# Delta rule: another order of the work inside a software-pipelined round

### What is the reference?

```python
def _L3_attn_ref(hidden_states, qkv_w, z_w, b_w, a_w, conv_w, dt_bias, A_log, norm_w, out_w):
    mixed = jnp.einsum('bth,ch->btc', hidden_states, qkv_w)
    # causal depthwise convolution with 4 taps, then split in q, k, v
    z = jnp.einsum('bth,vh->btv', hidden_states, z_w).reshape(b_, t_, H, DV)
    beta = jax.nn.sigmoid(bb)
    alpha = jnp.exp(-jnp.exp(A_log) * jax.nn.softplus(aa + dt_bias))
    def step(S, inp):
        q_t, k_t, v_t, beta_t, alpha_t = inp
        S = S * alpha_t[..., None, None]
        kv = jnp.einsum('bhk,bhkv->bhv', k_t, S)
        S = S + jnp.einsum('bhk,bhv->bhkv', k_t, (v_t - kv) * beta_t[..., None])
        return (S, jnp.einsum('bhk,bhkv->bhv', q_t, S))
    _, o = lax.scan(step, S0, (qt, kt, vt, bt, at))
    o = o * lax.rsqrt(jnp.mean(jnp.square(o), -1, keepdims=True) + EPS) * norm_w
    o = o * (z * jax.nn.sigmoid(z))
    return jnp.einsum('btv,hv->bth', o.reshape(b_, t_, VAL_DIM), out_w)
# in the stack:
x = _layernorm(x + _L3_attn_ref(x, ...), axis=-1)
```

### What was edited?

The window begins at another place of the pipeline: at the old round's `to_state(old, 0)` where it began at `from_state(old, 2)`. All of the work is the same; every engine's list is another. On TensorE the K projection now stands between Newton steps 1 and 2, `transpose_v` is one window later, between `measure(mid, 1)` and `double(mid, 1)`, and `transpose_k` behind `double(new, 0)`. On GpSimd `decay_kq` is two windows later in name, behind the next round's `start_inverse`. On VectorE the taps of V stand behind the gate, `decayed_scores` between them. On Sync the decay rows are loaded ahead of the product rows. The layer norm that follows (`join_up`) is placed in the two windows in which no new round comes.

```diff
--- before.py
+++ after.py
@@ -2361,16 +2357,16 @@
                     src = bass.ds(head, 1) if not isinstance(head, int) else slice(head, head + 1)
                     sp.dma_start(w_in[:], dram["w_in"][src, :, :, :]).then_inc(w_in_loaded, 16)
                     sp.dma_start(w_conv[:], dram["w_conv"][src, :, :, :]).then_inc(w_in_loaded, 16)
+                    wait(sp, d_ready, 1, first, 0)
+                    sp.sem_inc(place_free, 1)
+                    sp.dma_start(decay[:].rearrange("p t c -> p (t c)"), rows[src, 0, :, :].rearrange(
+                        "h t c -> (h t c)").partition_broadcast(P)).then_inc(decay_loaded, 16)
                     wait(sp, kq_decayed_ready, 1, first, 0)
                     sp.sem_inc(place_free, 1)
                     at_least(sp, last_ready, head)
                     sp.sem_inc(place_free, 1)
                     sp.dma_start(product[:].rearrange("p t c -> p (t c)"), rows[src, 1, :, :].rearrange(
                         "h t c -> (h t c)").partition_broadcast(P)).then_inc(product_loaded, 16)
-                    wait(sp, d_ready, 1, first, 0)
-                    sp.sem_inc(place_free, 1)
-                    sp.dma_start(decay[:].rearrange("p t c -> p (t c)"), rows[src, 0, :, :].rearrange(
-                        "h t c -> (h t c)").partition_broadcast(P)).then_inc(decay_loaded, 16)
                     wait(sp, out_ready, 1, first, 0)
                     sp.sem_inc(place_free, 1)
                     sp.dma_start(w_out[:], dram["w_out_delta"][src, :, :]).then_inc(w_out_loaded, 16)
@@ -2508,43 +2504,43 @@
                     tick.then_inc(out_ready, 1)
 
                 def window(new, mid, old):
+                    if old: to_state(old, 0)
+                    if old: result(old, 0)
+                    if mid: measure(mid, 1)
+                    if old: from_state(old, 1)
+                    if mid: transpose_v(mid)
+                    if old: solve(old, 1)
+                    if mid: double(mid, 1)
+                    if old: to_state(old, 1)
+                    if new: project(new, K)
+                    if mid: measure(mid, 2)
+                    if old: result(old, 1)
                     if old: from_state(old, 2)
-                    if new: project(new, K)
                     if mid: double(mid, 2)
                     if old: solve(old, 2)
                     if new: project(new, Q)
                     if old: to_state(old, 2)
+                    if mid: measure(mid, 3)
                     if old: result(old, 2)
-                    if mid: measure(mid, 3)
                     if old: from_state(old, 3)
+                    if mid: double(mid, 3)
+                    if old: solve(old, 3)
                     if new: project(new, V)
-                    if old: solve(old, 3)
-                    if mid: double(mid, 3)
                     if old: result(old, 3)
+                    if mid: measure(mid, 4)
                     if new: gram(new)
-                    if mid: measure(mid, 4)
+                    if mid: double(mid, 4)
                     if new: project(new, Z)
-                    if mid: double(mid, 4)
                     if new: turn(new)
+                    if mid: measure(mid, 5)
                     if new: attend(new)
-                    if mid: measure(mid, 5)
-                    if new: transpose_v(new)
-                    if new: transpose_k(new)
                     if mid: double(mid, 5)
                     if old: transpose_gated(old)
                     if new: measure(new, 0)
                     if mid: solve(mid, 0)
                     if old: project_out(old)
-                    if mid: to_state(mid, 0)
                     if new: double(new, 0)
-                    if mid: result(mid, 0)
-                    if mid: from_state(mid, 1)
-                    if new: measure(new, 1)
-                    if mid: solve(mid, 1)
-                    if new: double(new, 1)
-                    if mid: to_state(mid, 1)
-                    if mid: result(mid, 1)
-                    if new: measure(new, 2)
+                    if new: transpose_k(new)
 
                 pe.wait_ge(constants_ready, 2)
                 windows(pe, window)
@@ -2604,24 +2600,24 @@
                     nc.scalar.copy(gated_t[:], by_tile(o_bank)).then_inc(gt_copied, 1)
 
                 def window(new, mid, old):
+                    if old: scale_by_beta(old, 1)
+                    if mid: copy_v(mid)
+                    if new: first_tap(new, K)
                     if mid: copy_defect(mid, 2)
-                    if new: first_tap(new, K)
                     if old: scale_by_beta(old, 2)
                     if new: first_tap(new, Q)
                     if mid: copy_defect(mid, 3)
+                    if old: scale_by_beta(old, 3)
                     if new: first_tap(new, V)
-                    if old: scale_by_beta(old, 3)
+                    if mid: copy_defect(mid, 4)
                     if old: square(old)
-                    if mid: copy_defect(mid, 4)
-                    if new: silu(new)
                     if mid: copy_defect(mid, 5)
-                    if new: copy_v(new)
-                    if new: decay_k(new)
                     if old: copy_gated(old)
                     if new: copy_defect(new, 0)
+                    if new: silu(new)
                     if mid: scale_by_beta(mid, 0)
+                    if new: decay_k(new)
                     if new: copy_defect(new, 1)
-                    if mid: scale_by_beta(mid, 1)
 
                 act.wait_ge(constants_ready, 2)
                 windows(act, window)
@@ -2663,13 +2659,15 @@
                                             ALU.mult).then_inc(z_ready, 1)
 
                 def window(new, mid, old):
+                    if mid: start_inverse(mid)
+                    if old: decay_kq(old)
                     if new: strict(new)
-                    if new: decay_kq(new)
+                    if mid: scale_z(mid)
+                    if not new and not mid:
+                        for g in range(B - 1):
+                            join_up.root(pool, g)
                     if old: inverse_root(old)
-                    if new: start_inverse(new)
-                    if new: scale_z(new)
-                    for g in last_of(old):
-                        join_up.root(pool, g)
+                    if not new and not mid: join_up.root(pool, B - 1)
 
                 windows(pool, window)
 
@@ -2777,33 +2775,44 @@
                     if mid: update(mid, 2)
                     if new: tap(new, K, 2)
                     if old: next_state(old, 2)
+                    if not new and mid:
+                        dve.wait_ge(added, B * (H - 1) + 1)
+                        join_up.statistics(dve, 0)
+                    if not new and not mid:
+                        join_up.normalize(dve, 0)
                     if new: tap(new, K, 3)
+                    if new: tap(new, Q, 1)
                     if old: right_side(old, 3)
-                    if new: tap(new, Q, 1)
                     if new: tap(new, Q, 2)
-                    if new: tap(new, V, 1)
                     if mid: update(mid, 3)
+                    if not new and mid:
+                        dve.wait_ge(added, B * (H - 1) + 2)
+                        join_up.statistics(dve, 1)
+                    if not new and not mid:
+                        dve.wait_ge(added, B * (H - 1) + 3)
+                        join_up.statistics(dve, 2)
+                        join_up.normalize(dve, 1)
                     if new: tap(new, Q, 3)
                     if new: first_x(new)
                     if old: mean(old)
-                    if new: tap(new, V, 2)
-                    if new: tap(new, V, 3)
                     if mid: update(mid, 4)
                     if new: make_system(new)
                     if old: gate_out(old)
+                    if not new and not mid: join_up.normalize(dve, 2)
+                    if new: tap(new, V, 1)
+                    if mid: update(mid, 5)
                     if new: decayed_scores(new)
-                    if mid: update(mid, 5)
+                    if new: tap(new, V, 2)
+                    if new: tap(new, V, 3)
                     if old: add(old)
+                    if new: update(new, 0)
                     if mid: next_state(mid, 0)
-                    if new: update(new, 0)
                     if mid: right_side(mid, 1)
                     if new: update(new, 1)
                     if mid: next_state(mid, 1)
-                    for g in last_of(old):
-                        dve.wait_ge(added, B * (H - 1) + (g + 1))
-                        join_up.statistics(dve, g)
-                        if g:
-                            join_up.normalize(dve, g - 1)
+                    if not new and not mid:
+                        dve.wait_ge(added, B * H)
+                        join_up.statistics(dve, B - 1)
 
```

(2 more changed lines are left out.)

### Where does the old version spend its time?

The page is one execution under the profiler, slowest core; times in us unless marked ns, Lnnn a source line. Parts: engine busy times, 40 slices in busy tenths (PEclk is TensorE's granted clock), DMA queues, the critical chain, the costliest instruction groups (busy, mean ns, idle before and its releaser), DMA issues. The chain is left out here.

```text
span 2811.1 us, 45631 instructions
## 1 busy us (share of the span) xinstructions
PE 2419.9 (86%) x15017; PEld 1635.7 (58%) x15017; DVE 1626.7 (58%) x3341; ACT 1199.4 (43%) x3219; POOL 698.2 (25%) x640
## 2 busy tenths in 40 slices
PE   6998897999999968997699865459999999999867
PEld 3554564455555534554356544238888888888744
DVE  2555445555555546774477645546666676766524
ACT  4553222555555535553355424214444444444312
POOL 0001001000000017771477422112233233322200
PEclk9999898999999987997699977579999999999969
DMA  0000000000000000000000000010000000001000
GB/s 25 5 4 0 23 17 10 4 4 4 4 4 4 4 17 10 1 0 11 27 2 0 2 9 15 3 42 35 2 35 34 35 1 34 35 1 36 1 18 15
DMA packets 22691, 37.29 MB, mean 13 GB/s; under 512 B 5632, under 2 KB 15904, under 8 KB 20544
## 3 DMA queue, kind: packets, MB, share of 16 engines
q1 hardware_dynamic: 22592, 36.06, 3.9%
HBM read 34.61 MB, written 1.18 MB: 13 GB/s over the span
## 5 line engine op out<-in xcount | busy, mean ns | idle before, releaser
L846 DVE TENSOR_REDUCE full_neg_max<-psum 128x2 f32<-128x1024 f32 x128 | 156.7, 1224 | 96.3 <-PE psum L666 95.3
L2586 ACT COPY delta_defect<-psum 128x512 f32<-128x512 f32 x160 | 93.8, 586 | 263.5 <-PE psum L2448 263.5
L2448 PE MATMUL psum<-delta_system,delta_inverse 128*128 128x128 f32 x1280 | 176.1, 280 | 16.4 <-DVE delta_inverse L2727 12.8
L2459 PE MATMUL psum<-delta_inverse,delta_defect 128*128 128x128 f32 x1280 | 174.1, 279 | 16.5 <-ACT delta_defect L2586 16.5
L2459 PEld LDWEIGHTS psum<-delta_inverse,delta_defect 128*128 128x128 f32 x1280 | 157.7, 191 | 38.7 <-ACT delta_defect L2586 36.6
L794 ACT ACTIVATE full_probs<-psum,full_neg_max 128x512 f32<-128x512 f32 x256 | 174.4, 691 | 2.1 <-DVE full_neg_max L846 2.1
L2448 PEld LDWEIGHTS psum<-delta_system,delta_inverse 128*128 128x128 f32 x1280 | 155.3, 191 | 30.1 <-DVE delta_inverse L2727 29.6
L2727 DVE SCALAR_TENSOR_TENSOR delta_inverse<-delta_inverse,psum 128x512 f32<-128x512 f32 x160 | 109.1, 682 | 108.8 <-PE psum L2459 108.8
L680 PEld LDWEIGHTS psum<-identity,full_probs 128*128 128x128 f32 x1024 | 112.8, 141 | 95.5 <-issue 90.7
L2685 DVE SCALAR_TENSOR_TENSOR delta_kq<-psum,delta_w_conv,delta_kq 128x511 f32<-128x511 f32 (+2 forms) x192 | 142.7, 744 | 40.7 <-ACT delta_kq L2563 39.5
L851 DVE COPY full_probs_t<-psum 128x512 f32<-128x512 f32 x128 | 88.5, 691 | 129.1 <-PE psum L680 129.1
(11 more groups left out here) (407 smaller groups left out, 5695.8 us busy)
## 6 DMA issues: line engine op xcount, KB each, us to landing
delta_product<-decay_rows SPq DMA_DIRECT2D x8, 1024.0 KB, 5.2
delta_decay<-decay_rows SPq DMA_DIRECT2D x8, 1024.0 KB, 7.4
experts_w<-in_w_experts SPq DMA_DIRECT2D x8, 384.0 KB, 3.0
full_w_land<-in_w_attn SPq DMA_DIRECT2D x8, 256.0 KB, 2.7
delta_w_in<-in_w_in SPq DMA_DIRECT2D x8, 256.0 KB, 2.5
local_w_qkv<-in_w_qkv_local SPq DMA_DIRECT2D x2, 768.0 KB, 4.3
x_tok<-in_tokens SPq DMA_DIRECT2D x4, 256.0 KB, 2.8
causal_w_land<-in_w_attn SPq DMA_DIRECT2D x4, 256.0 KB, 2.7
```

The source lines that it names most:

```text
L846: nc.vector.tensor_reduce(neg_max[:, s % STEPS, :], score_banks[s % 2][:, :, 0:width(s)], AX_X, ALU.max, negate=True).then_inc(max_ready, 1)
L2448: tick = nc.tensor.matmul(defect_bank[:, bass.ts(t, P)], x[:, t, :], w[:, t, :])
L2459: tick = nc.tensor.matmul(r_bank[:, bass.ts(t, P)], defect[:, t, :], x[:, t, :])
```

### How long did it take before?

| what | value |
|---|---|
| time, median of 3 | 2808.94 us (2808.5 to 2812.31) |
| profiled execution, its own time | 2812.86 us, span 2811.1 us |
| delta rule in the trace | from about 1857 us to about 2680 us of the span |
| one round in the steady part | 24.39 us (the same `measure` at 2004.66 and at 2029.05) |
| 2300 to 2400 us | PE busy 96.42, PEld 84.86, DVE 69.15, ACT 43.33, POOL 28.99 us of 100; granted clock 1.00 |
| whole program | PE 86%, PEld 58%, DVE 58%, ACT 43%, POOL 25% of the span |

### What was predicted before the run?

TensorE, busy 96.4 of 100 us, was taken as the bound, with only its idle starts to win. 0.2 us a round, 6 us in 31 rounds, plus about 3 us in the drain gave 9 us: 2800 us, range 2782 to 2813.

### Did it help?

Change in run time: -1.5%.

| | before | after |
|---|---|---|
| time, median | 2810.62 us | 2767.16 us (2766.71 to 2768.85) |
| ratio of after to before | | 0.9845, 95% interval 0.9828 to 0.9862 |
| span of the profiled execution | 2811.1 us | 2767.0 us |
| one steady round | 24.39 us | 23.15 us (23.23 as a mean, the starts of heads among them) |
| first projection of the delta rule to the end of its last transposition | 1857.63 to 2680.94, 823.3 us | 1856.55 to 2637.00, 780.5 us |

The kernel became 43.5 us faster; 42.8 us of it lie inside the delta rule. From the starts of the scan that opens each round (`delta_d_t`), that splits as follows: the 28 steady intervals 32.7 us (683.0 to 650.3); the first projection to the first scan 2.6 us; the first two intervals 3.2 us; the last interval 2.4 us (25.59 to 23.14); what follows the last scan 2.0 us (65.14 to 63.18).

The account below looks back on a forecast made before the run.

Parts of the forecast that it names:

- VectorE in arrears: Ahead of measure 1: two V taps, scores and add, 0.7 us each, stand before update 0, costing about 0.5 us a round.
- the old stalls: TensorE's first Newton steps in the old order, with 0.4 to 0.7 us of filler, lost about 1.4 us a round.
- the small gaps: Some of the steady round's 0.1 us gaps on TensorE fall away, set against 1.5 us of new losses.
- what the old round loses: By the starts, the waiting first Newton steps lost 0.50 + 0.62 + 0.27 = 1.4 us a round.
- list of new losses: New order's losses at measure 1, doubles 1 to 4 and the transposed gate, 1.5 us a round in all.
- the transposed gate: A place in the new steady round said to lose 0.2 us.
- The other new stalls: Gaps before doubles 2 and 3 keep about 0.66 us of filler, lose about 0.3 us each; double 1 loses 0.14.
- Double 1: Newton step 1's double in the new round, said to lose 0.14 us.
- The drain: Statistics and normalization held the chain's right side 2.2 us; moved into idle places, they give about 3 us over two windows.
- The strongest counter-case: Decay rows land late at new heads, seven could lose 2 us each, about 2815 us; slower by over 0.2% given 0.20.

### Why the prediction missed the size

The prediction said 9 us faster (2800 us, 2782 to 2813); the kernel became 43.5 us faster (2767.2 us), outside the range. The direction was right, and so was the mechanism in the main: fewer stalls of TensorE ahead of the first Newton steps, somewhat larger ones ahead of the later ones. It was mis-sized at 0.2 us a round where 1.24 us were won. The terms that failed are a VectorE in arrears that did not come (0.5 us predicted, 0.17 us measured and from another cause), the old stalls (1.4 predicted, 1.70 measured) and the small gaps (0.3 us won predicted, 0.6 measured). With 0.12 us less at the other new stalls that makes the missing 1.04 us a round.

**The main cause of the measured outcome.** TensorE starts its products with fewer breaks in the delta rule's steady rounds: of a round of 24.39 us, 2.61 us were stall between products, and after the change 1.37 us of a round of 23.15 us, with the same 21.78 us of issue. That is 1.24 us a round and 33 us over the 28 steady intervals (their mean with the starts of heads is 23.23 us). The stalls are latencies: between a Newton step's `measure` and `double`, ScalarE copies the defect, and between `double` and the next `measure`, VectorE updates the inverse; about 1 us has to be filled with other products each time. The three gaps that were starved (ahead of measure 1, double 1 and measure 2) stood 1.70 us before and 0.38 us after. The gaps ahead of double 2 and double 3 now stand 0.56 us where they stood nothing, and all other places lost 0.48 us: 1.32 - 0.56 + 0.48 = 1.24. With the K projection taken out of the gap ahead of measure 2 and put back behind it, ScalarE's list following, that gap alone stood 0.83 us and the kernel took 2789.2 us, 22 us more than the changed one. With the two transpositions put back to where they were, the gaps ahead of measure 1 and double 1 stood 1.25 us where they had stood 0.38 us, and the kernel took 2806.2 us, 39 us more, 0.4 of the 1.26 us a round being a side effect of V's taps, which had to move along. The gap ahead of double 1 is filled for two trips since the change: `from_state` now stands behind measure 1, and `solve` waits for VectorE's right side 0.77 us behind it. Without the transposition there, that trip and not the copied defect held TensorE.

**But no single move has the gain.** The kernel before with only the transpositions moved into those two gaps closed them (1.33 to 0.46 us), lost 0.58 us at `to_state` and 0.50 us ahead of measure 5, and took 2823.8 us, 13 us more than before. With these two neighbours matched, and the decay load and the layer norm as in the change, it took 2804.9 us: the loss had moved to measure 4 (0.68 us), where `gram` had been taken away. The whole order pays because each gap that gives its filler away gets another one: K's projection ahead of measure 2 for the transpositions' old neighbourhood, V's projection and `result` ahead of measure 4 for `gram`, Z's ahead of measure 5. How much V's new place is worth by itself was not measured, nor what GpSimd's new order adds: no run changed either alone.

**Step: what the old round loses.** The prediction counted 0.50 + 0.62 + 0.27 = 1.4 us. All three waits were read correctly, but each of the three groups that waited loses another 0.10 us: its next neighbour starts 0.99 to 1.00 us behind it and not 0.89 us. With that the three gaps are 1.70 us. The Trainium skill, page "TensorE: Matmul & The Clock Gate", section "Step-by-step: what each phase is for", says that weight loads are pulled ahead of products in flight; by that rule a product that waits has no load running ahead of it. The trace agrees: the stalled groups' first weight load and first product have the same start, in most others the load starts 0.11 us earlier.

**Step: the small gaps.** The prediction set them aside as "some of the small gaps of 0.1 us", about 0.3 us won. All other places together were 0.91 us before and 0.43 us after, of which only about 0.1 us was in its own list of new losses. Of the old ones, 0.14 us ahead of V's projection (it waited for K's last tap) with 0.08 us behind it, 0.09 us ahead of `result(3)` and 0.11 us inside it, and 0.10 us at `to_state` are gone. Each was too small to be marked in the timeline; only start-to-start times show their sum.

**Step: VectorE in arrears ahead of measure 1, 0.5 us.** The prediction had two taps of V, the scores and the add, 0.7 us each, hold up update 0. This was the largest single error, since there are no arrears. In the changed kernel's round the scores start at 2100.98 and update 0 at 2104.14: 3.16 us for a queue of 2.8 us. V's last tap ended at 2103.09, the add behind it started at 2103.24, 1.09 us after the output projection, as it did in the kernel with the transpositions put back, in which V's taps stand elsewhere, so it waited for TensorE and not for the queue. VectorE was then idle for 0.20 us ahead of update 0. Measure 1 starts 1.84 us behind double 0, against 1.83 us in that other kernel. It is 0.07 us late, 0.17 us with what it loses behind the wait, because the products in the gap issue for 1.77 us only. The price of 0.7 us an operation was not the error. The scores are followed by the next operation after 0.60 us, but V's two taps start 0.77 us apart, and the second records 0.75 us. The Trainium skill, page "Perfetto Trace Analysis", section "DVE / Act Engine Instruction (TENSOR_ADD, Activation, etc)", says that a record runs from the start in the ALUs to the acknowledged write, and that the next instruction may prefetch before that end. The trace agrees for the scores, whose record of 0.68 us is overlapped by 0.08 us, and shows no overlap between V's two taps, of which the second updates what the first wrote. The 0.2 us predicted at the transposed gate is 0.06 us. From which start of the queue the 0.5 us were worked out, the prediction does not say.

**The other new stalls.** The gaps ahead of double 2 and double 3, with 0.66 us of filler, lose 0.28 us each (predicted about 0.3), and measure 2 loses nothing. Double 1 was priced at 0.14 us and the place loses 0.21 us, but the wait is another one: `solve` stands 0.10 us for VectorE's right side and takes 0.11 us longer, and the double behind it waits for nothing. In total the prediction's list of new losses, 1.5 us, measured 1.05 us.

**The drain.** The layer norm's statistics and normalization, taken out of the way of the last rounds, were to give 3 us. Measured are 2.0 us behind the last scan and 1.2 us in the last interval between scans, where the first statistics had stood in a full round. The kernel before with only the layer norm and the decay load moved was 3.5 us shorter from the first projection to the last transposition, 2.3 us of it in the drain and the last interval. The rest was at the other end: the first scan came 4.2 us behind the first projection and not 6.9 us, as its decay rows were the first and no longer the second of two transfers, and half of that was lost again in the first interval. This gain at the start of the stage stood in no term of the sum.

**The strongest counter-case.** The prediction priced the decay rows' load at each head at up to 2 us, seven times, for 14 us. The wait is there, 8.8 us of VectorE in seven times, the longest 2.2 us, but most of it is caught up inside the round; the 28 steady intervals are (23.23 - 23.15) x 28 = 2.2 us longer for it. The landing was taken from the median of the old order, 7.4 us, where it was the second of two 1 MB transfers; as the first of them it took 5.5 us. Where V's taps were moved late in the kernel before and the rows still came second, seven heads did cost 11 us; with the rows first and the neighbours matched it was 3.5 us. That speaks for the reordered load as what keeps this small, though the neighbours differ too.

### What carries over to other kernels?

Where one engine is near full and bound by chains of short round trips, write a ledger: the start-to-start time of each group less what it issues when nothing waits. It shows the sum that can be won, and that fillers are a budget; price a new order for all gaps at once, since a filler moved opens the gap that it leaves. Every other engine's list has to follow a moved product: a ScalarE tap left ahead of a copy cost 1.5 us a round when its projection moved behind it, and the kernel took 2828.8 us where it took 2789.2 us with ScalarE's list following. A filler also covers the other trips that cross its gap: look which of them ends last there, as here the right side ahead of `solve` and not the copied defect. Before an engine is said to be in arrears, take the time at which its queue can start and the time at which its last operation is first wanted; here 3.16 us lay between them for 2.8 us of work.

### What was not expected of the hardware?

- A busy share doesn't bound the stall: PE read 96.4 us of 100 busy while 2.61 of 24.39 us (11%) were stall, since the records of products overlap; after, with 99.95 us busy, 1.37 of 23.15 us (6%) still are.
- A stalled group of eight products, one whose first weight load starts together with its first product, takes 0.99 to 1.00 us until the next may start. This holds in all nine kernels here, but for a few places where the next one waits itself. Others mostly take 0.89 us.
- VectorE's records of 128x512 overlap by 0.08 us where the next operation is independent: those of 0.68 us are followed after 0.60 us, and a tap of 0.74 us after 0.66 us. Taps that follow each other on the same tile don't: V's start 0.77 us apart with records of 0.73 us, in the changed kernel.
